# Attention: four row scores in each step with a lead of ten, and the maxima's transpose behind the fourth row score of the next half

## What was changed

The lead of the row scores becomes ten units from before step 0 on (22 units ahead of step 0), with four units in every step. The turn of half h stands behind the fourth unit of half h+1 in place of the second (that of half 0 is left where it was), and the last half's turn stands at the head of the step after the last unit.

```diff
-EARLY_UNITS = FIRST_UNITS + 5
-
 WARM_TURN, WARM_UNIT, WARM_KEYS, WARM_END = 44, 2, 12, 10
-CATCH_UP, AHEAD_UNITS = 5, 12
+AHEAD_UNITS = 10
+TURN_BEHIND = 4
...
     fills = {step: [] for step in range(-1, steps)}
-    done = 0
+    done, last_turn = 0, steps
     for step in fills:
-        upto = EARLY_UNITS + int(CATCH_UP * (step + 1))
-        if step >= 0:
-            upto = min(upto, FIRST_UNITS + STEP_UNITS * (step + 1) + AHEAD_UNITS, units)
+        upto = min(FIRST_UNITS + STEP_UNITS * (step + 1) + AHEAD_UNITS, units)
+        if step == last_turn:
+            fills[step].append(("turn", NH - 1))
         for u in range(done, upto):
             fills[step].append(("unit", u))
             h, n = divmod(u - FIRST_UNITS, UNITS)
-            if u >= FIRST_UNITS and n == 1:
+            if u >= FIRST_UNITS and n + 1 == (TURN_BEHIND if h else 2):
                 fills[step].append(("turn", h))
             if u == units - 1:
-                fills[step].append(("turn", NH - 1))
+                last_turn = step + 1
```

## What the kernel has to compute

```python
q, k, v = (qkv[:, :, i].transpose(0, 2, 1, 3) for i in range(3))
attn = jax.nn.softmax(jnp.einsum('bhqd,bhkd->bhqk', q, k) * hd ** (-0.5), axis=-1)
o = jnp.einsum('bhqk,bhkd->bhqd', attn, v)
```

## Where the time went without the edit

| what | value |
|---|---|
| median of 3 executions | 955.94 us (953.6 to 959.12) |
| profiled execution, its own time | 954.98 us |
| profiled execution, span of the slowest core | 953.5 us |
| spans of the 8 cores | 948.2 to 953.5 us |
| TensorE busy | 687.9 us (72%) |
| VectorE busy | 677.0 us (71%) |
| ScalarE busy | 542.6 us (57%) |
| row maxima on VectorE (L2763) | 472 of 683 ns, 292.9 us |
| exponentials on ScalarE (L2836) | 256 of 1022 ns, 247.5 us |

### One profiled run, no edit

One profiled execution on the slowest core, in us unless ns is written; L12 is line 12 of the kernel. 1 busy time (PEld: TensorE's weight loads), 2 busy tenths in 40 slices (PEclk: granted clock), 3 DMA queues, 4 the chain that ended last, 5 costly groups with the idle time before them and its releaser, 6 DMA issues. The chain is left out here.

```text
span 953.5 us, 16424 instructions; the slowest of 8 cores (948.2 to 953.5 us)
## 1 busy us (share of the span) xinstructions
PE 687.9 (72%) x5108; PEld 343.2 (36%) x5108; DVE 677.0 (71%) x1361; ACT 542.6 (57%) x676; POOL 255.6 (27%) x240
## 2 busy tenths in 40 slices
PE   1233674245667999999875896699999998466885
PEld 0121233123533533333333385253333334334464
DVE  3676656879875799999607568679999961787623
ACT  4877862146734378777771634436777777354332
POOL 1122326346544003000001743400450000354343
PEclk9656786557987799999996997689999999778898
DMA  8994000040034101000002203410100000031000
GB/s 254 335 310 156 0 1 1 0 142 3 1 101 105 34 2 35 2 2 2 2 1 56 88 2 110 107 34 2 35 2 2 2 1 2 18 126 40 1 1 13
DMA packets 18468, 50.77 MB, mean 53 GB/s; under 512 B 3904, under 2 KB 10957, under 8 KB 15950
## 3 DMA queue, kind: packets, MB, share of 16 engines
q1 hardware_dynamic: 18384, 49.71, 16.9%
HBM read 45.16 MB, written 4.47 MB: 52 GB/s over the span
## 5 line engine op out<-in xcount | busy, mean ns | idle before, releaser
L2763 DVE TENSOR_REDUCE arena<-ps 128x1 f32<-128x512 f32 x472 | 292.9, 683 | 40.8 <-PE ps L2671 38.7
L2836 ACT ACTIVATE arena<-ps 128x1024 f32<-128x1024 f32 x256 | 247.5, 1022 | 77.2 <-PE ps L2693 76.7
L2671 PE MATMUL ps<-arena 48*128 48x512 bf16 x512 | 164.1, 414 | 13.9 <-DMA arena<-qk 10.0
L2709 PE MATMUL ps<-arena 128*32 128x256 f32 x2048 | 160.3, 393 | 3.3 <-ACT arena L2836 1.4
L2693 PE MATMUL ps<-arena 49*128 49x512 bf16 x512 | 115.8, 385 | 4.6 <-ACT arena L2836 3.9
L2671 PEld LDWEIGHTS ps<-arena 48*128 48x128 bf16 x512 | 44.1, 97 | 149.3 <-issue 147.3
L2004 POOL TENSOR_TENSOR arena<-arena,neghalf 128x4 f32<-128x4 f32 (+1 forms) x12 | 16.6, 1382 | 250.7 <-DVE arena L1967 113.3
L2138 PE MATMUL ps<-arena,w 128*128 128x512 bf16 (+1 forms) x244 | 60.1, 409 | 17.4 <-DVE arena L2130 16.4
L2709 PEld LDWEIGHTS ps<-arena 128*32 128x32 f32 x2048 | 43.6, 108 | 71.7 <-issue 66.6
L2633 POOL COPY arena<-arena 128x64 f32<-128x64 f32 x64 | 11.6, 236 | 186.6 <-PE ps L2709 186.4
L1399 PE MATMUL ps<-ident,arena 128*128 128x128 f32 x108 | 20.0, 343 | 48.4 <-DVE arena L1295 19.7
(11 more groups left out here) (390 smaller groups left out, 1160.3 us busy)
## 6 DMA issues: line engine op xcount, KB each, us to landing
arena<-in_ada_w SPq DMA_DIRECT2D x6, 1536.0 KB, 21.2
arena<-in_w SPq DMA_DIRECT2D x7, 1024.0 KB, 11.4
arena<-qk SPq DMA_DIRECT2D x72, 64.0 KB, 2.2
qk<-arena SPq DMA_DIRECT2D x16, 256.0 KB, 2.3
arena<-in_cond_w SPq DMA_DIRECT2D x1, 3584.0 KB, 14.0
arena<-in_w SPq DMA_DIRECT2D x3, 768.0 KB, 8.7
arena<-in_w SPq DMA_DIRECT2D x1, 2048.0 KB, 24.5
arena<-in_ada_w SPq DMA_DIRECT2D x1, 1792.0 KB, 10.4
```

Source lines behind the costliest of these rows:

```text
L2671: return nc.tensor.matmul(m.ps[:, bank:bank + BANK], q_st[rows, s, j // 2, q * P:(q + 1) * P], k_st[rows, s, j // 2, half * BANK:(half + 1 ...
L2709: mm = nc.tensor.matmul(m.ps[32 * j:32 * j + 32, PV_BANK + cols.start:PV_BANK + cols.stop], v_st[:, h // 2 % 2, t, j, :], prob[:, step % S ...
L2763: nc.vector.tensor_reduce(maxes[:, h % 2, col, half:half + 1], m.ps[:, bank:bank + BANK], AX.X, ALU.max).then_inc(maxed.sem, 1)
L2836: nc.scalar.activation(prob[:, step % SLOTS, 2 * r:2 * r + 2, :].rearrange("p j n -> p (j n)"), m.ps[:, (2 + 2 * r) * BANK:(4 + 2 * r) * B ...
```

## Expected

VectorE and TensorE were taken to bound each attention step together. 956 + 4 (middle boundaries) + 4 (last boundaries) - 2 (ends) = 962 us; predicted 961.5 us, range 950 to 971.

## Measured

The kernel now needs 0.88% more time.

| | before | after |
|---|---|---|
| median of all executions | 962.6 us (18) | 965.38 us (18) |
| ratio, with its 95% interval | | 1.0088 (1.0058 to 1.0119) |
| profiled execution, its own time | 954.98 us | 963.34 us |
| span of its slowest core | 953.5 us | 961.7 us |

The kernel became 0.9% slower; the profiled executions differ by 963.34 - 954.98 = 8.4 us. (The medians are of all executions; the ratio leaves disturbed ones out.)

A forecast was written before the change was run, and what follows sets the result against it.

The forecast's parts named there:

- Only two steps lie between, and TensorE waits 1.3 to 1.9 us for the stores: At every boundary: stores end at 388.8 to 389.4 against next key scores at 387.47; three steps (389.98) hid it.
- VectorE idles about 1.0 us in place of 0.75 at 12 middle boundaries, +0.3 us each, +4 us: Middle boundaries: scores already in the banks bridge some 0.6 us of TensorE's wait, VectorE idles the rest; +4 us.
- The credit: Behind each transpose: its wait for the negation (0.28 us) and VectorE's 0.75 us idle go; at most 10.5 us over 14 boundaries.
- +2 us at each layer's last boundary: There ScalarE sets the pace, two steps take about 4.3 us and nothing bridges the wait; +4 us for two layers.
- -1 us a layer for row scores that end sooner: Layer ends: row scores end half a step later, saving at most half of some 2 us; -2 us in the sum.
- The starts cancel: Layer starts: five more row scores before step 0 cost about what four in place of five a step return behind it.
- The way to the other side: Stores land by 387.5 or their wait falls into VectorE's slack; about 9 us come back, 947 us; faster given 0.19.

## Review

### Why the kernel became slower, and where the prediction was off

The main cause is a deadline that only the two parts together create: with the lead alone changed the kernel took 957.0 us (ratio 1.0020), with the transpose alone moved 951.2 us (0.9967), and in neither do key scores wait for a store. With a lead of ten, the fourth row score of a half lies one step later than the second, so the transpose of the previous half's maxima moves from three steps ahead of the key scores that need them to two. The chain behind it (transpose, ScalarE's copy behind the exponentials of that step, four stores issued 0.6 us apart, the last one's completion) ends 3.69 us after the first store's issue, and the key scores waited for it at all 14 boundaries, 15.9 us in all where the kernel before has none. Storing the maxima by two DMAs in place of four took away the 12 middle waits, left about 1.0 us of 2.36 at each layer's last boundary, and brought the changed kernel to 945.3 us, ratio 0.989 to before; the same two stores in the kernel before gave 0.9999. So what went with two stores, the waits and what followed them, had cost 18.2 us of the two layers' attention (358.99 us with four stores, 340.80 with two), and had hidden a gain of 350.25 - 340.80 = 9.5 us over the kernel before.

Point by point:

- **Only two steps lie between, and TensorE waits 1.3 to 1.9 us for the stores.** The mechanism was right. The wait was smaller, 0.85 to 1.0 us in the middle. The end of the stores was forecast well: 388.8 to 389.4 with key scores at 382.45, that is 6.35 to 6.95 us behind them, and it was 390.49 - 383.93 = 6.56. But the two steps were taken as 2 x 2.51 = 5.02 us. The step that holds the transpose took longer (key scores at 383.93 and 386.78, 2.85 us apart), and a last row score kept TensorE busy until 389.16 + 0.39 = 389.55, 5.62 us behind.
- **VectorE idles about 1.0 us in place of 0.75 at 12 middle boundaries, +0.3 us each, +4 us.** This is the step that failed, the term that was mis-sized: a middle half grew by 0.6 us, twice that. (The forecast's own 1.0 - 0.75 is 0.25, 3 us at 12 boundaries.) Its cost side was about right: with four stores and with two a middle half differs by (110.61 - 105.07)/5 = 1.1 us, against 1.0 forecast, and VectorE sat idle 0.69 + 0.42 us behind the late key scores. The credit was too large: the changed order, free of the deadline, saves (107.44 - 105.07)/5 = 0.47 us a half, not 0.75, and VectorE still sits idle 0.34 us behind the transpose. 1.1 - 0.47 = 0.6. With the transpose alone moved the credit was smaller still, 0.23 us a half. The whole idle gap of 0.75 us had been counted as gain. VectorE's waits for row scores from 340 to 500 us show both sides: 5.3 us before, 8.3 in the changed kernel, 2.5 with two stores.
- **+2 us at each layer's last boundary, and -1 us a layer for row scores that end sooner.** Both fall into the seventh and last halves, which gave +2.7 us in all where +4 - 2 = +2 had been forecast; the two terms were not measured apart. The wait for the store was 2.36 us in both layers, about as expected. The kernel before has a wait of 1.88 and 1.53 us for the negation at its last transposes, which fell to about 0.5 and had been left out. With two stores the seventh halves took 0.85 and 1.39 us less than before (20.41 and 20.36 us), so a credit of about the forecast size was there, part of it from that shorter wait.
- **The starts cancel.** In total they did, -0.5 and +0.4 us, but each holds one of the 12 middle boundaries with its wait (0.92 and 1.00 us), some 2 x 0.6 = 1.2 us of loss by the figure for a middle half, so the rest of the two starts took about as much less. With two stores both starts take 28.92 us against 30.61 and 29.70 before; the granted clock was 0.94 over the 30.61 us and 1.00 over the others.
- **The sum.** Forecast +5.6 us, slower with 54%; measured +0.88%, 8.4 us. The direction and the deadline held, and the forecast came out a third short: +6.1 us from ten middle halves where +4 had been put on twelve boundaries, +2.7 in place of +2 at the ends, -0.1 at the starts.
- **The way to the other side**, stores landing in time, was priced at 947 us; when the stores did land in time in the middle, the kernel took 945.3 us.

The Trainium skill, "DMA: Bandwidth & Descriptors", section "Anatomy of one DMA — SWDGE (gpsimd) path", puts some 2 us of fixed cost on a DMA issued from GpSimd, most of it behind the last byte. For these stores of 1 KB issued from SyncE the trace agrees in size and not in where it lies. One issue takes 0.57 us, so the last of four was issued at 386.83 + 2.43 - 0.57 = 388.69, and the key scores went on at 390.52, 1.8 us later. GB/s moved from 386 to 391 us, in 40 slices:

```profile
GB/s 0 0 0 0 0 0 0 0 0 0 0 0 0 0 0 0 139 0 0 0 0 8 0 0 0 0 8 0 0 0 0 8 0 0 0 0 0 66 0 0
```

The last store's data (the third 8) moved at about 389.9, 1.2 us behind its issue, and TensorE went on 0.6 us later. Two thirds of the 1.8 us lie ahead of the data.

### What to carry to other kernels

Before something is moved later in a pipelined schedule, count the steps to its consumer and lay the whole chain behind it against them: queue position on each engine, issues one after another, completion. Two changes that are each harmless can together cross such a deadline, so try them together and each alone. And when a store is on a deadline, count its issues: here two DMAs in place of four, with the same bytes, turned a loss of 0.9% into a gain of 1.1%, while off the deadline they were worth nothing. When a wait is taken away, credit only the part of the idle time that it alone explains.

### What the runs showed of the hardware

A pause of TensorE can cost more than its length. The timeline after on the slowest core, at the first layer's last boundary, then its stretches (length, busy us and instructions of TensorE, its weight loads, VectorE, ScalarE, GpSimd, granted clock, DMA share, GB/s):

```profile
475.19 1.07 PE L2708 MATMUL ps<-arena 128*32 128x256 f32 x16
478.59 0.26 PEld L2692 LDWEIGHTS ps<-arena 49*128 49x128 bf16 x4 [2.82 <-issue]
478.62 1.04 PE L2692 MATMUL ps<-arena 49*128 49x512 bf16 x4 [2.36 <-DMA arena<-arena]
479.39 1.94 ACT L2835 ACTIVATE arena<-ps 128x1024 f32<-128x1024 f32 x2 [2.37 <-PE ps L2692]
...
479.59 1.93 PE L2708 MATMUL ps<-arena 128*32 128x256 f32 x16
```

```profile
459.20:475.00 15.80, 15.14 (x148) 5.15 (x145) 13.12 (x24) 12.39 (x15) 0.00 (x0) 1.00 0.01 3
475.00:479.00 4.00, 1.64 (x20) 0.68 (x20) 0.00 (x0) 1.94 (x2) 0.00 (x0) 0.89 0.01 1
479.00:482.00 3.00, 3.00 (x24) 0.73 (x20) 0.00 (x0) 2.23 (x3) 0.00 (x0) 0.50 0.00 0
482.00:485.00 3.00, 2.94 (x23) 0.82 (x19) 0.00 (x0) 2.16 (x3) 0.00 (x0) 0.51 0.00 0
```

TensorE did 1.64 us of work in the 4 us from 475 on, and waited 2.36 us of them in one piece. Behind that the granted clock fell from 1.00 to 0.50, from 2.4 to 1.2 GHz, for some 6 us. The sixteen value products took 1.93 us in place of 1.07, and the last half 16.94 us in place of 15.87. The same happened at this boundary on all eight cores. With two stores the pause is about 1.0 us, the clock stays at 1.00 on all eight, and the last half takes 15.88. The middle waits of about 0.9 us left the clock at 1.00 on the slowest core. The Trainium skill, "TensorE: Matmul & The Clock Gate", section "What's actually happening", says that the clock takes one of two states, set by how busy the engine has been; the rows agree.

The kernel before has such falls as well, behind its last wait for the negation:

```profile
470.56 0.27 PE L2657 MATMUL ps<-ident,arena 128*16 128x128 f32 x1 [1.88 <-DVE arena L2792]
```

```profile
780.00:784.00 4.00, 4.00 (x29) 1.25 (x32) 0.00 (x0) 2.78 (x4) 0.00 (x0) 0.57 0.01 1
```

All eight cores wait 1.88 us in the first layer. On four of them, the slowest among them, the clock stays at 1.00; on the other four it falls to 0.50 to 0.54 in stretches of 3 us. The slowest core's fall comes in the second layer, behind a wait of 1.53 us. So in these traces the length of a pause alone does not tell whether the clock falls. What share of the loss the clock has was not isolated: in the changed kernel the last half took 1.07 us more in the first layer and 0.20 us more in the second, and the kernel before lost some in its second layer's seventh half, 21.75 us against 21.26 in the first.
